# Context cross-attention rebuilt: all queries first, 128-row blocks across heads, block-matrix values, tail spread over the next chunk

### Which function is being tuned?

```python
def _L1_xattn_ref(query, key_value, Wq, bq, Wk, bk, Wv, bv, Wo, bo):
    ...
    q = (query @ Wq + bq).reshape(B, Nq, H, D).transpose(0, 2, 1, 3)
    k = (key_value @ Wk + bk).reshape(B, Nkv, H, D).transpose(0, 2, 1, 3)
    v = (key_value @ Wv + bv).reshape(B, Nkv, H, D).transpose(0, 2, 1, 3)
    attn = jnp.einsum('bhqd,bhkd->bhqk', q, k) * scale
    attn = jnp.clip(attn, -CLAMP, CLAMP)
    attn = jax.nn.softmax(attn, axis=-1)
    attn = jnp.where(jnp.any(jnp.isnan(attn)), jnp.asarray(1.0 / Nkv, attn.dtype), attn)
    x = jnp.einsum('bhqk,bhkd->bqhd', attn, v).reshape(B, Nq, Cq)
    return x @ Wo + bo
...
x = x + _L1_xattn_ref(_layernorm(x, axis=-1), ctx_768, ...)
```

### Which lines change?

All eight chunks of queries are normalised, turned and projected into qF before any score, and the NaN test follows there: if it finds one, queries and keys are overwritten by zero, so that all scores are equal; the mean-value matmuls, DL and the pass at the end are gone. The 1232 columns of weights (16 heads x 77 keys) are turned in ten blocks of up to 128 columns, across head boundaries, all copied out by ScalarE. The values stand in a block matrix VB (zeros off the blocks, 7 heads of 17 columns per output group, 3 groups), placed by 25 small DMAs per batch; a group takes 5, 5 and 2 matmuls. The tail of chunk c-1 is spread over the ten steps of chunk c, beside the scores of c+1. GpSimd adds the bias to X, VectorE the result. The code is unrolled instead of looped.

```diff
-    EW = 32
-    AG = P // EW
-    VW = E1 + 2
-    W = {n: {x: sb(f"W{n}_{x}", [P, KD, D], F32R) for x in ("hi", "lo")} for n in "qkvo"}
+    HC = H1 * C
+    NI = (HC + P - 1) // P
+    VW = E1 + 1
+    GH = P // VW
+    NO = (H1 + GH - 1) // GH
+    PAIRS = (("hi", "hi"), ("hi", "lo"), ("lo", "hi"))
+
+    heads_of = [range(o * GH, min(H1, (o + 1) * GH)) for o in range(NO)]
+    tiles_of = [range(hs[0] * C // P, (hs[-1] * C + C - 1) // P + 1) for hs in heads_of]
...
+            sp.wait_ge(s["hm"], 1)
+            sp.wait_ge(s["v1"], B)
+            for b in range(B):
+                if b >= 2:
+                    sp.wait_ge(s["av"], (2 * b - 2) * NI)
+                for h, i in pieces:
+                    o = h // GH
+                    r0, r1 = max(h * C, i * P), min(h * C + C, i * P + P)
+                    at = (h - o * GH) * VW
+                    sp.dma_start(VB[r0 - i * P:r1 - i * P, b % 2, first_of[o] + i - tiles_of[o][0], at:at + VW],
+                                 V1[r0 - h * C:r1 - h * C, b, h, :]).then_inc(vb[b % 2], 16)
...
+            def add_bias(n):
+                pool.wait_ge(s["z"], n + 1)
+                xt = k.X[:, n * TC:(n + 1) * TC, :]
+                pool.tensor_tensor(xt, xt, bo[:].unsqueeze(1).broadcast_to([P, TC, D]), ALU.add).then_inc(s["bo"], 1)
...
+            add_bias(0)
+            for n in range(NCH):
+                less_max(n)
+                if n % 2 == 0 and n // 2 + 1 < B:
+                    mask_k(n // 2 + 1)
+                if n + 1 < NCH:
+                    add_bias(n + 1)
...
+            def cleared(t, shape):
+                return dve.copy_predicated(t, nani[:, 0:1].unsqueeze(2).broadcast_to(shape),
+                                           zero[:, 0:1].unsqueeze(2).broadcast_to(shape))
 
             def split_q(n):
...
+                q = qF[:, :, n * CH:(n + 1) * CH]
+                if n:
+                    dve.wait_ge(s["sc"], n * TC * NG)
+                link(cleared(q, [P, KD, CH]))
+                link(dve.tensor_copy(qS["hi"][:], q))
+                dve.tensor_tensor(qS["lo"][:], q, f32(qS["hi"][:]), ALU.subtract).then_inc(s["qs"], 1)
...
+            for n in range(2, NCH):
+                stage_z(n)
+                if n == 2:
+                    keep_v()
+                if n % 2 and (n + 1) // 2 < B:
+                    x_stats(k, dve, link, s["stat"], (n + 1) // 2)
+                if n == 4:
+                    split_w("o")
+                split_z(n)
...
             dve.wait_ge(s["qf"], NCH * KD)
             link(dve.tensor_tensor(acc[:], acc[:], acc[:], ALU.not_equal))
             dve.tensor_reduce(nan[:, 0:1], acc[:], AX.X, ALU.max).then_inc(s["naned"], 1)
             dve.wait_ge(s["nanall"], 1)
-            dve.wait_ge(s["dl"], NCH * TC + 1)
-            link(dve.tensor_copy(nani[:, 0:1], nan[:, 1:2]))
-            for i, b in enumerate(BATCHES):
-                dve.copy_predicated(DL[:, b * TB:(b + 1) * TB, :],
-                                    nani[:, 0:1].unsqueeze(2).broadcast_to([P, TB, D]),
-                                    FB[:, b:b + 1, :].broadcast_to([P, TB, D])).then_inc(s["sel"], 1)
-                if i >= B // 2:
-                    dve.wait_ge(s["sel"], i + 1)
-                    xt = k.X[:, b * TB:(b + 1) * TB, :]
-                    dve.tensor_tensor(xt, xt, DL[:, b * TB:(b + 1) * TB, :], ALU.add).then_inc(s["added"], 1)
-            dve.wait_ge(s["added"], B)
+            link(dve.tensor_copy(nani[:], nan[:, 1:2]))
+            link(cleared(kF[:], [P, NG, B * C]))
+            link(dve.tensor_copy(kS["hi"][:], kF[:]))
+            link(dve.tensor_tensor(kS["lo"][:], kF[:], f32(kS["hi"][:]), ALU.subtract))
+            dve.sem_inc(s["ksplit"], 1)
+            for g in range(NG):
+                for x in ("hi", "lo"):
+                    i = dve.tensor_tensor(KM[x][:, 0, g, :].rearrange("p (h c) -> p h c", c=C),
+                                          f32(kS[x][:, g, 0:C]).unsqueeze(1).broadcast_to([P, HG, C]),
+                                          hm[:].unsqueeze(2).broadcast_to([P, HG, C]), ALU.mult)
+            i.then_inc(s["km"], 1)
+            split_q(0)
+
+            def clip(n, u):
+                t, g = divmod(u, NG)
+                v = n % 2 * TC + t
+                dve.wait_ge(s["sc"], n * TC * NG + u + 1)
+                if n >= 2:
+                    dve.wait_ge(s["pt"], (n - 1) * NI)
+                dve.tensor_scalar(PS[:, v, g * GW:(g + 1) * GW].rearrange("p (a c) -> p a c", a=2),
+                                  k.psum[:, 0:2, 0:HW], CLAMP, -CLAMP, ALU.min, ALU.max).then_inc(s["clip"], 1)
+                if g == NG - 1:
+                    dve.wait_ge(s["clip"], n * TC * NG + u + 1)
+                    dve.tensor_reduce(m1[:, v, :], PS[:, v, :].rearrange("p (h c) -> p h c", c=C),
+                                      AX.X, ALU.max).then_inc(s["mx"], 1)
+
...
+            def add_out(n, t):
+                dve.wait_ge(s["yo"], n * TC + t + 1)
+                dve.wait_ge(s["bo"], n + 1)
+                xt = k.X[:, n * TC + t, :]
+                dve.tensor_tensor(xt, bank[6 + t % 2][:, 0:D], xt, ALU.add).then_inc(s["xadd"], 1)
+
+            for c in range(-1, NCH + 1):
+                for i in range(NI):
+                    if c + 1 < NCH and i < TC * NG:
+                        clip(c + 1, i)
+                    if c >= 1:
+                        t = 0 if i < 5 else 2
+                        if i in (1, 5):
+                            norm_out(c - 1, t)
+                            norm_out(c - 1, t + 1)
+                        if i in (3, 7):
+                            split_out(c - 1, t)
+                            split_out(c - 1, t + 1)
+                        if i in (4, 8):
+                            add_out(c - 1, t)
+                            add_out(c - 1, t + 1)
+                    if i == 8 and c + 2 < NCH:
+                        split_q(c + 2)
+            dve.wait_ge(s["xadd"], NCH * TC)
...
+            def keep_turned(n, i):
+                j = n * NI + i
+                act.wait_ge(s["pt"], j + 1)
+                if j >= 3:
+                    act.wait_ge(s["av"], j - 2)
+                r = rows_of(i)
+                act.activation(PT[0:r, j % 3, :], bank[2 + j % 2][0:r, :], ACT.Copy).then_inc(s["ptc"], 1)
...
+            for c in range(-1, NCH + 1):
+                for i in range(NI):
+                    if 0 <= c < NCH:
+                        keep_turned(c, i)
+                        if i == 5:
+                            keep_outs(c, 0)
+                        if i == 9:
+                            keep_outs(c, 1)
+                    if c >= 1:
+                        if i == 0:
+                            keep_outs(c - 1, 2)
+                        if i in (2, 6):
+                            t = 0 if i < 5 else 2
+                            split_out(c - 1, t)
+                            split_out(c - 1, t + 1)
+                    if c + 1 < NCH and i in (3, 5, 7, 9):
+                        weights(c + 1, (i - 3) // 2)
...
+            def turn_weights(n, i):
+                j = n * NI + i
+                if i == 0:
+                    pe.wait_ge(s["ex"], (n + 1) * TC)
+                if j >= 2:
+                    pe.wait_ge(s["ptc"], j - 1)
+                r = rows_of(i)
                 for t in range(TC):
-                    i = pe.transpose(bank[4 + h % 2][0:C, t * P:(t + 1) * P], PS[:, u * TC + t, h * C:(h + 1) * C],
-                                     k.ident[:])
-                i.then_inc(s["pt"], 1)
...
+            def weigh(n, i):
+                j, b = n * NI + i, n // 2
+                pe.wait_ge(s["ptc"], j + 1)
+                if i == 0:
+                    pe.wait_ge(vb[b % 2], (b // 2 + 1) * len(pieces) * 16)
+                r = rows_of(i)
+                for o in range(NO):
+                    if i in tiles_of[o]:
+                        y = n * NO + o
+                        if i == tiles_of[o][0] and y >= 2:
+                            pe.wait_ge(s["ou"], y - 1)
+                        w = len(heads_of[o]) * VW
+                        m = pe.matmul(bank[4 + y % 2][0:w, :], VB[0:r, b % 2, first_of[o] + i - tiles_of[o][0], 0:w],
+                                      PT[0:r, j % 3, :], start=i == tiles_of[o][0], stop=i == tiles_of[o][-1])
+                m.then_inc(s["av"], 1)
 
...
+            for c in range(-1, NCH + 1):
+                for i in range(NI):
+                    if 0 <= c < NCH:
+                        turn_weights(c, i)
+                    if c + 1 < NCH and i < TC * NG:
+                        scores(c + 1, i)
+                    if c >= 1:
+                        t = 0 if i < 5 else 2
+                        if i in (1, 5):
+                            turn_out(c - 1, t)
+                            turn_out(c - 1, t + 1)
+                        if i in (2, 6):
+                            turn_back(c - 1, t)
```

(270 more changed lines are left out.)

185 lines of the change are left out of this document (62 added, 123 removed).

### What does the profiler show before the change?

One profiled execution on the slowest core, in us unless ns is written; L12 is line 12 of the kernel. 1 busy time (PEld: TensorE's weight loads), 2 busy tenths in 40 slices (PEclk: granted clock), 3 DMA queues, 4 the chain that ended last, 5 costly groups with the idle time before them and its releaser, 6 DMA issues. The chain is left out here.

```text
span 3032.1 us, 41857 instructions
## 1 busy us (share of the span) xinstructions
PE 2659.9 (88%) x14756; PEld 2112.7 (70%) x14756; DVE 1568.7 (52%) x3071; ACT 1425.6 (47%) x2472; POOL 684.7 (23%) x526
## 2 busy tenths in 40 slices
PE   4797896987956558999959999999999999999999
PEld 3565665665642335555448899999999999999998
DVE  5746547447469855555475544434434434444433
ACT  3474574664736412333235554444444444444444
POOL 4673755746820222222120000000000000000000
PEclk7698797896978758999979999999999999999999
DMA  2000000000000000000020000000000000000000
GB/s 81 1 1 2 1 1 2 1 2 0 1 29 0 0 16 1 1 0 0 0 60 11 11 11 11 15 11 13 13 11 15 11 11 15 11 11 8 8 22 29
DMA packets 38470, 34.11 MB, mean 11 GB/s; under 512 B 12876, under 2 KB 33792, under 8 KB 38144
## 3 DMA queue, kind: packets, MB, share of 16 engines
q1 hardware_dynamic: 38272, 31.53, 3.6%
HBM read 27.33 MB, written 4.19 MB: 10 GB/s over the span
## 5 line engine op out<-in xcount | busy, mean ns | idle before, releaser
L1741 DVE TENSOR_TENSOR hS_lo<-hF,hS_hi 128x512 fp32r<-128x512 f32 x512 | 354.8, 693 | 827.1 <-ACT hS_hi L1847 826.2
L1844 ACT ACTIVATE hF<-psum,b 128x512 f32<-128x512 f32 x512 | 353.1, 690 | 733.6 <-PE psum L1905 733.5
L1920 PE MATMUL psum<-W_hi,hS_lo 128*128 128x256 f32 x2048 | 579.1, 283 | 0.0
L1920 PE MATMUL psum<-W_lo,hS_hi 128*128 128x256 f32 x2048 | 578.9, 283 | 0.0
L1920 PE MATMUL psum<-W_hi,hS_hi 128*128 128x256 f32 x2048 | 578.5, 282 | 0.0
L1920 PEld LDWEIGHTS psum<-W_hi,hS_hi 128*128 128x128 f32 x2048 | 390.0, 190 | 28.1 <-issue 3.5
L1920 PEld LDWEIGHTS psum<-W_lo,hS_hi 128*128 128x128 f32 x2048 | 390.4, 191 | 18.0
L1920 PEld LDWEIGHTS psum<-W_hi,hS_lo 128*128 128x128 f32 x2048 | 390.4, 191 | 0.0
L1847 ACT ACTIVATE hS_hi<-psum,b 128x512 fp32r<-128x512 f32 x512 | 349.0, 682 | 0.0
L1905 PE MATMUL psum<-zT_hi,W_hi 128*128 128x512 f32 x1024 | 324.9, 399 | 2.5 <-DVE zT_lo L1702 2.5
L1905 PE MATMUL psum<-zT_lo,W_hi 128*128 128x512 f32 x1024 | 319.6, 393 | 0.0
(11 more groups left out here) (336 smaller groups left out, 4301.3 us busy)
## 6 DMA issues: line engine op xcount, KB each, us to landing
rawe<-in_L_ffn_W_dram SPq DMA_DIRECT2D x64, 256.0 KB, 2.7
X<-in_x_dram SPq DMA_DIRECT2D x4, 1024.0 KB, 11.2
out_dram<-X SPq DMA_DIRECT2D x8, 512.0 KB, 2.9
b<-in_L_ffn_b_dram SPq DMA_DIRECT2D x1, 1024.0 KB, 7.3
H<-in_L_ffn_w_down_dram SPq DMA_DIRECT2D x1, 704.0 KB, 6.9
H<-in_L_ffn_w_gate_dram SPq DMA_DIRECT2D x1, 640.0 KB, 4.6
H<-in_L_ffn_w_up_dram SPq DMA_DIRECT2D x1, 640.0 KB, 5.8
rWl<-in_L_xattn_Wlkv_dram SPq DMA_DIRECT2D x1, 512.0 KB
```

The costliest lines, as they stand in the source:

```text
L1741: dve.tensor_tensor(hS["lo"][:, m % NH, :], hF[:, m % 2, :], f32(hS["hi"][:, m % NH, :]), ALU.subtract).then_inc(s["hs"], 1)
L1844: act.activation(hF[:, m % 2, :], bank[4 + m % 2][:], ACT.Gelu_apprx_tanh, bias=bias)
L1920: i = pe.matmul(bank[t][:, 0:D], hS[x][:, m % NH, t * P:(t + 1) * P], w2(y, e % 2, f), start=f == 0 and j == 0, stop=f == F1 - 1 and j == 2)
```

### How fast was the old version?

| | |
|---|---|
| Median of 3 runs | 3027.79 us |
| Profiled execution: time / span | 3033.97 us / 3032.1 us |
| PE busy over the span | 2659.9 us (88%) |
| DVE / ACT / POOL busy | 1568.7 / 1425.6 / 684.7 us |
| Context attention, first instruction to last | 1062.8 to 1543.3 us |
| First transposes of weights (L1519) | 1153.3 us |
| Last transposes of weights (L1519) | 1509.7 us |
| Mean granted PE clock | 0.916 of full speed |

### What happened to the run time?

New time over old: 0.9685, so faster.

The changed kernel takes 2933.89 us (median of 4 runs, 2926.83 to 2937.41), against 3027.54 us in 4 runs of the kernel before: ratio 0.9685, 95% interval 0.9661 to 0.9709. That is 93.6 us less by the medians. The profiled execution has a span of 2935.6 us, against 3032.1 us; with 2937.41 us it is the slowest of the four.

A forecast was written before the change was run, and what follows sets the result against it. The prediction took TensorE's work per turn as the bound. The loop saves 102 us, the dropped final pass 24, the longer start loses 36: net 90 us saved, 2938 us, range 2900 to 2975.

The forecast's parts named there:

- What bounds the stage: In the changed stage TensorE sets the pace, busy 45.7 of 50 us at a granted clock of 0.97.
- The loop: From first scores to last projection: about 404 us becomes 302 us, 102 saved, with a turn of 34 us instead of 47.
- Fewer blocks: TensorE's weighing goes from sixteen to twelve matmuls, 4 us less; turning from sixteen to ten blocks, 4 us less, per turn.
- The moved query work: Query projection and its transposes, some 5 to 6 us of TensorE a turn, move ahead of the loop.
- The spread tail: With a chunk's output tail spread out, most of its waits are covered; 5 us of waits allowed per turn.
- The end pass: The final pass of predicated copies and adds, 1520 to 1543 us, goes: 24 us saved.
- The longer start: Ahead of the scores: seven more projections, 36 to 39 us; mean-value matmuls give back 10; serial NaN test, mask, split 10; 36 lost.
- The feared side: VectorE and GpSimd hinder each other: VectorE's 21 us per turn stretch to 49, end about 3043 us; slower by over 0.2% 0.03.

### Why was the prediction right?

It forecast 2938 us in a range of 2900 to 2975 us; 2933.9 us were measured. The main cause is that TensorE has less work in a turn, the work on one chunk of 512 rows: it was busy for 42.58 us in a turn before and is for 28.73 us after, both at full clock, while its waits in a turn hardly changed (4.5 and 3.9 us). A turn so fell from about 47.8 us (47.1 to 48.4 in the trace) to 32.65 us at full clock, and first scores to last result of the last chunk took 297.7 us instead of 403.7.

- **What bounds the stage.** TensorE's turn was taken as the bound, before and after. Right: with TensorE's work kept and only its waits shortened the kernel took 2914.05 us, and with more blocks for TensorE 2950.23 us.
- **The loop, forecast at 302 us instead of 404.** It took 297.7 instead of 403.7. The turn was forecast at 29 us of work and 5 us of waits, 34 us. At full clock it was 28.7 and 3.9 us, of which 1.81 us wait for the last exponential and 0.56 + 1.40 us for a split of the output. That the seven turns came to 234.0 us against the 238 forecast is luck in part. Two of them were slower in the profiled execution, 39.66 and 37.10 us, as the granted clock fell to 0.50 after a wait, 11.5 us that were not in the sum. The over-priced waits and the first turn, which has no tail yet and took 26.5 us where 34 were counted, covered them.
- **Fewer blocks, priced at 8 us a turn.** The saving in weighing and turning was there, 16.5 to 12.2 and 9.9 to 6.1 us busy a turn at full clock, but it was put down to the count alone, 16 to 12 matmuls and 16 to 10 blocks. That step failed. With the count alone put back the kernel took 2950.23 us, 16 us more, and TensorE's work grew by 6.3 us a turn, of which 1.8 us filled a wait. The rest is the stationary matrix of the value matmuls, which the forecast had left out: with one block per head, 32 columns written to rows of their own took 2975.65 us and 128 columns added into the whole group 2950.54 us, 3.9 us of work a turn.
- **The moved query work, priced at 5 to 6 us a turn.** That was too much. In a turn before the change, at full clock, the projections take 2.9 us from start to start and their eight transposes some 0.9 us. The error cancels the one in the line above: 6.3 + 3.9 + 3.7 us come to the 13.9 us by which TensorE's work fell, where 8 and 5 to 6 had been forecast. This share was not tried by itself and is argued from the traces.
- **The spread tail.** Its waits were said to be mostly covered. With the tail in one place the kernel took 2962.87 us, 29 us more; its waits grew by only 1 to 2 us a turn, and the rest is the granted clock, between 0.78 and 0.90. With the block count undone as well the kernel took 2983.87 us. The 29 us are not a part of the gain in work: before the change the query work stood between the stages of the tail, whose waits for VectorE's normalised output were 1.8 us in a turn. With that work moved ahead, spreading keeps the waits from growing and the clock from falling.
- **The end pass, 24 us saved.** 23.5 us are gone from the trace, in which TensorE had done nothing.
- **The longer start, 36 us lost.** It was 34.8 us. Within it the NaN test, masks and first split kept TensorE idle for 12.74 us, where 10 were allowed; some 2.0 us of that are the subtraction of the first split, which took 3.25 us beside GpSimd's bias addition and 1.23 us where it ran alone.
- **The feared side, VectorE and GpSimd in each other's way.** It is real but mostly off the path. VectorE worked 21.7 us in a turn, near the 21 estimated and far from the feared 49, which is a factor of 2.3 where the copies that it was read from, 6.71 us against a third of 7.03, give 2.9. The predicated copy now in each turn took 1.34 to 1.37 us throughout. The subtraction behind it took 1.23 us alone and up to 3.26 beside GpSimd; in the turns TensorE waited for it only 2.0 us in all.

The query work between two stages of the old kernel's tail, on TensorE at full clock:

```profile
1291.55 0.44 PE L1542 MATMUL psum<-ident,ZD 128*128 128x128 f32 x2 [0.18 <-DVE ZD L1299]
1291.74 0.71 PE L1494 MATMUL psum<-zS_hi,Wq_hi 128*128 128x512 f32 x2
...
1294.60 0.40 PE L1550 MATMUL psum<-Wo_hi,oS_hi 128*128 128x256 f32 x2
```

The Trainium skill, "TensorE: Matmul & The Clock Gate", section "HAM oscillation — how this bites in real kernels", tells that idle gaps of TensorE can return its clock to half rate, so that the next work starts slow. The trace agrees in part: the granted clock was 0.50 in the 12 us behind the waits of 1.81 and 1.65 us that end at 1202 and 1204 us, and with the order of instructions changed, so that these waits shrank or went, there was no such stretch between 1182 and 1420 us. But behind the same wait of 1.81 us at 1241, 1274, 1344 and 1376 us the clock stayed at 1.00.

### What carries over to other kernels?

Where TensorE is the bound and still waits in a chain of small stages, spread those stages over the steps of the next chunk: in these runs a wait was paid once as idle time and, in some turns, again as a slower clock. Price a small matmul by the step from one start to the next in its own sequence, since here a narrow stationary matrix between full-width transposes cost more than one padded with zeros. A test whose result is nearly always "no" belongs where its consequences can be carried out beside the work of the engine that is the bound: overwriting the queries takes VectorE 1.35 us a chunk, beside TensorE's work in all chunks but the first, and replaced a serial pass of 23.5 us.

### What did the runs show of the hardware that was not expected?

- A 77 x 32 stationary matrix with 512 columns of float32 streamed, between groups of four 77-column transposes, makes a step of 1.57 us; the same with a 77 x 128 matrix takes 1.30 us, although its weight load is longer (190 ns against 108 ns). The value matmul itself is 0.12 us shorter (0.98 and 0.86 us to the next start) and the transposes 0.15 us (0.59 and 0.44 us). The two also differ in the PSUM rows that they write, 32 or 128, and in whether they add.
- The Trainium skill, "TensorEngine Tiling (Array Packing)", section "Key Properties", says that changing the tiling mode drains the array. That agrees with a cost at both changes of width, but no run here separates a drain from another cause.
- The granted clock differed between kernels with the same or nearly the same work: in the window from 1170 to 1220 us it was 0.74 in the changed kernel, whose turns open with a wait of 1.81 us, 0.91 with only the order of instructions changed, and 0.93 with sixteen blocks and no such wait. The order alone was worth 20 us, of which at most 8 us were waits.
- The subtraction in VectorE's split of the queries took 1.23 us alone and 2.12 to 3.26 us beside GpSimd's bias addition or masks. It looks like a wait and not like a lower rate: one that started at 1201.04 us ended at 1204.30, 1.1 us after GpSimd's addition (1200.41 to 1203.21). The predicated copy, with one source broadcast from a single element, took 1.34 to 1.37 us beside GpSimd too. A predicated copy from a full matrix of 2048 columns had taken 2.4 to 6.7 us before.
